# One launch of gated linear attention and a routed MoE: reordering queues of TensorE, ScalarE and VectorE

**Trace summary.** How to read it: one execution, slowest core, us unless ns; L and a number is a source line. 1 busy time by engine, 2 the same in 40 slices (tenths; PEclk the granted TensorE clock), 3 DMA queues, 4 the chain that set the end, 5 groups by cost and what they waited for, 6 DMA issues and landing times.

```text
span 226.7 us, 5526 instructions
## 1 busy us (share of the span) xinstructions
PE 192.6 (85%) x1912; PEld 146.0 (64%) x1912; DVE 141.1 (62%) x571; ACT 115.6 (51%) x347; POOL 92.3 (41%) x119
## 2 busy tenths in 40 slices
PE   2998898979797989874773998999999999886981
PEld 1967586858586767663663995665565666555871
DVE  0154678889989898997343434555455555224983
ACT  2377568585867868561314012655555555330221
POOL 8000000874737455474546550555545555500000
PEclk9999699999999999998898899999999999996999
DMA  5999999999999865121899106499996542259961
GB/s 151 331 379 266 245 197 276 420 388 411 407 393 414 333 206 192 53 84 46 299 417 411 64 0 185 124 278 395 402 406 228 159 136 74 90 176 425 420 243 59
DMA packets 22910, 57.70 MB, mean 255 GB/s; under 512 B 3622, under 2 KB 13547, under 8 KB 22755
## 3 DMA queue, kind: packets, MB, share of 16 engines
q1 hardware_dynamic: 17922, 42.24, 55.2%
q0 software_dynamic: 4960, 15.12, 17.9%
HBM read 36.56 MB, written 23.09 MB: 263 GB/s over the span
## 4 chain that ended last, share of the span: by engine, by line
PE 46%; DVE 25%; ACT 15%; DMA 7%; issue 4%; SPq 1%; DVEq 0%; POOLq 0%; POOL 0%
PE QK L450 10%; PE tB L450 8%; PE SC L450 6%; PE VO L450 5%; PE X L450 5%; DMA choice_rows<-soft,dest 4%; DVE w_r L931 4%; ACT w_r L740 4%; DVE w_r L1129 3%; PE PX L450 2%; PE tA L688 2%; PE tB L688 2%; PE SC L694 2%; DMA w_r<-choice_rows 2%; PE tA L450 2%
## 5 line engine op out<-in xcount | busy, mean ns | idle before, releaser
L419 POOL DMA_INDIRECT slot_rows<-rows,slot_u x48 | 48.0, 999 | 38.8 <-DVE rows L1040 26.5
L441 POOL DMA_INDIRECT choice_rows<-soft,dest x32 | 31.4, 980 | 33.4 <-DVE dest L1119 29.8
L450 PEld LDWEIGHTS QK<-spare,w_r 128*128 128x128 f32 x128 | 17.1, 209 | 0.6 <-DMA w_r<-in_wk 0.2
L450 PE MATMUL QK<-spare,w_r 128*128 128x128 f32 x128 | 17.4, 294 | 0.0
L740 ACT ACTIVATE w_r<-VO 64x128 f32<-64x128 f32 (+1 forms) x48 | 14.6, 305 | 0.5
L981 DVE SCALAR_TENSOR_TENSOR soft<-tB,soft 128x512 f32<-128x512 f32 x8 | 5.5, 682 | 13.5 <-ACT soft L785 13.5
L931 DVE COPY_PREDICATED w_r<-cst,SC 128x1024 f32<-128x1024 int32 x8 | 10.5, 1309 | 4.9 <-PE SC L450 4.4
L789 ACT ACTIVATE v_ln<-mvy,cst 128x1 f32<-128x1 f32 x8 | 2.4, 295 | 19.9 <-DVE mvy L942 19.9
L450 PE MATMUL QK<-w_r,Sst 128*64 128x192 f32 x112 | 12.2, 338 | 0.2 <-ACT Sst L740 0.2
L450 PE MATMUL SC<-sdT,sh_h 96*128 96x256 f32 x32 | 8.7, 393 | 3.8 <-DVE sh_h L1048 3.6
L450 PE MATMUL tB<-spare 128*128 128x128 f32 x64 | 11.1, 326 | 0.7 <-DMA wg<-in_wg 0.7
(11 more groups left out here) (165 smaller groups left out, 506.2 us busy)
## 6 DMA issues: line engine op xcount, KB each, us to landing
w_r<-in_experts SPq DMA_DIRECT2D x27, 640.0 KB, 8.4
w_r<-choice_rows SPq DMA_DIRECT2D x8, 768.0 KB, 9.3
slot_rows<-spare SPq DMA_DIRECT2D x1, 4512.0 KB, 29.5
late<-slot_rows SPq DMA_DIRECT2D x32, 141.0 KB, 3.0
spare<-in_experts SPq DMA_DIRECT2D x5, 640.0 KB, 13.1
choice_rows<-spare POOLq DMA_DIRECT2D x4, 768.0 KB, 12.1
choice_rows<-spare POOLq DMA_DIRECT2D x2, 1536.0 KB, 13.8
late<-in_x SPq DMA_DIRECT2D x1, 1024.0 KB, 9.4
```

The source lines that it names most:

```text
L419: pool.indirect_dma_start(slots, bass.IndirectOffsetOnAxis(ap=slot_u[m][:, k:k + 1], axis=0), rows[:, m, :], None, bounds_check=last_slot, ...
L441: pool.indirect_dma_start(parts, bass.IndirectOffsetOnAxis(ap=dest[q][:, :], axis=0), eo[q][:, :], None, bounds_check=last_part, oob_is_er ...
L450: return pe.matmul(o, a, b, start=start, stop=stop, skip_group_check=True)
```

**Starting point.**

| | before |
|---|---|
| median of 3 runs | 228.78 us (227.46 to 229.31) |
| profiled execution, own time | 228.51 us |
| its span | 226.7 us |
| granted TensorE clock, mean | 0.968 |
| TensorE matmul busy | 192.6 us (85%) |
| VectorE busy | 141.1 us (62%) |
| ScalarE busy | 115.6 us (51%) |
| GpSimd busy | 92.3 us (41%) |
| DMA | 57.70 MB, 255 GB/s mean |

**Task.**

```python
x = _layernorm(x + _L0_attn_ref(x, Wq, Wk, Wv, Wg1, Wg2, bg2, Wgate, norm_w, Wo))   # x: (2, 512, 256) f32
x = _layernorm(x + _L0_ffn_ref(x, gate_w, gate_up_proj, down_proj, shared_gate_w, shared_up_w, shared_down_w))

# attention: 16 heads of 16, chunks of 64 tokens, state S carried along the sequence
gk = log_sigmoid(x @ Wg1 @ Wg2 + bg2) / 16
G = cumsum(gk)                                   # inside each chunk
A = where(tril, (Q * exp(G - G[0]) * scale) @ (K * exp(G[0] - G)).T, 0)
o = (Q * scale * exp(G)) @ S + A @ V
S = S * exp(G[-1]) + (K * exp(G[-1] - G)).T @ V
o = o * rsqrt(mean(o * o) + eps) * norm_w * silu(x @ Wgate)      # per head
attn = o @ Wo

# feed-forward: 64 experts, 6 of them per token, 64 places per expert
scores = softmax(xf @ gate_w.T)
topk_w, topk_idx = top_k(scores, 6)
pos = place of the choice within its expert, in the order of tokens   # over 64: dropped
g, u = split(gathered @ gate_up_proj)
routed = scatter_add((silu(g) * u) @ down_proj * weight)
shared = silu(xf @ shared_gate_w.T) * (xf @ shared_up_w.T) @ shared_down_w.T
ffn = routed + shared
```

**Modification.** The order alone changes; no instruction is added, dropped or resized. On TensorE `attend` (the products of the masked scores with the values) goes ahead of `t_x1` (the transposes of the norm's output). In the last step all of `shared_in(0)` stands right behind `attend`, and `t_x1` and `logits` stand ahead of the rest; half of `shared_in(1)` moves from step 8 into step 7. In step 8 `count` goes ahead of `shared_step(1)`. On ScalarE `ev_logits` goes ahead of `spread_q` and `ev_low`, and in the last step `ev_x1` and `ev_logits` go ahead of `gate_in` and `rms` respectively. On VectorE `give_places` and `weigh` of the last tile go ahead of `shared_hidden(0)`.

```diff
--- before.py
+++ after.py
@@ -640,21 +640,20 @@
                     values(i + 1, 1 - par)
                     t_k(i + 1, 1 - par)
                     scores(i + 1, 1 - par)
-                if prev and not last and not after:
+                if now:
+                    attend(i, par)
+                if last:
+                    shared_in(0, range(SM))
+                if prev and not after:
                     t_x1(i - 1, 1 - par)
                 if now:
-                    attend(i, par)
                     attend_state(i, par)
-                if last:
-                    t_x1(i - 1, 1 - par)
-                    shared_in(0, range(0, 1))
-                if prev and not last and not after:
+                if prev and not after:
                     logits(i - 1, 1 - par)
                 if now:
                     mean_squares(i, par)
                 if last:
-                    logits(i - 1, 1 - par)
-                    shared_in(0, range(1, SM))
+                    shared_in(1, range(0, 1))
                 if alive(i + 2, NT):
                     low_rank(i + 2, par)
                     output_gate(i + 2, par)
@@ -667,12 +666,11 @@
                 if now:
                     out_proj(i, par)
                 if after:
-                    shared_in(1, range(0, 1))
+                    shared_in(1, range(1, SM))
                     t_x1(i - 1, 1 - par)
-                    shared_in(1, range(1, SM))
                     logits(i - 1, 1 - par)
+                    count(i - 1, 1 - par)
                     shared_step(1, False, True)
-                    count(i - 1, 1 - par)
             run_tiles(tile_step)
             for m in range(EARLY.start + 2, EARLY.stop + 1):
                 shared_step(m, m < EARLY.stop, True)
@@ -837,20 +835,17 @@
                     spread_q(i + 1, 1 - par)
                     ev_k(i + 1, 1 - par)
                     ev_v(i + 1, 1 - par)
-                if prev and not last:
+                if prev:
                     ev_x1(i - 1, 1 - par)
                 if now:
                     gate_in(i, par)
-                if last:
-                    ev_x1(i - 1, 1 - par)
-                    rms(i, par)
+                if prev:
+                    ev_logits(i - 1, 1 - par)
                 if nxt and not start:
                     spread_q(i + 1, 1 - par)
                 if alive(i + 2, NT):
                     ev_low(i + 2, par)
-                if prev:
-                    ev_logits(i - 1, 1 - par)
-                if now and not last:
+                if now:
                     rms(i, par)
                 if prev:
                     softmax(i - 1, 1 - par)
@@ -1084,12 +1079,11 @@
                     scaled(i, par)
                 if nxt:
                     causal(i + 1, 1 - par)
-                if after:
-                    shared_hidden(0)
                 if prev:
                     give_places(i - 1, 1 - par)
                     weigh(i - 1, 1 - par)
                 if after:
+                    shared_hidden(0)
                     shared_hidden(1)
             run_tiles(tile_step)
             run_shared(dve, shared_step, EARLY)
```

**Predicted.** The prediction took a serial chain over three engines as the bound, its gain in the last two steps: 3.4 us from the end of the tiles plus about 0.2 from ordinary steps, 228.78 - 3.6 = 225.2 us, range 224.0 to 226.9.

**Effect.** The edit saved 1.2% of the run time.

The changed kernel takes 226.38 us in the median (224.04 to 230.32, 20 runs) against 229.33 us before (226.66 to 235.2, 20 runs). The ratio is 0.9878, with a 95% interval from 0.9843 to 0.9914: faster by 1.2%, or about 2.8 us. The medians and ranges are those of all runs; every ratio here compares only the runs of each kernel that were not slow, which are those within 1.5% of its fastest.

A forecast was written before the change was run, and what follows sets the result against it.

The forecast's parts named there:

- step 7's idle on VectorE: Step 7, VectorE idle 3.20 us before the logits' copy: choice and serial chain to the last tile's norm move by 3.2 us.
- The ordinary steps: Seven steps before step 7: masked copy still waits for the scores' products, so 0 to 0.5 us gained together.
- Step 8's logits: Step 8, no shared products left between transposes and logits: an estimated 0.3 us more gained.
- The count and the places: Step 8, the count's products no longer stand behind the shared expert's first down product: another 0.7 us gained.
- the start of the down product: Step 8, shared expert's first down product waits for the last tile's places: about 119.9 instead of 122.61, 2.7 us earlier.
- The pairs to the end: After the shared work: TensorE reaches the pairs at about 134.0 instead of 137.50; pairs and final norm follow unchanged.
- The strongest way to the other side: Shared expert's stretch after 120: lower clock, 7 us more for 14, about 232 us; slower by over 1%: chance 0.03.
- The scatters: Last tile's six scatters, 1.29 us each, start near 120.5; slot rows there by about 131, not holding the pairs.

**Why the prediction was right about the gain and too high on its size.**

The forecast was 3.6 us less (225.2 us, range 224.0 to 226.9); 226.38 us against 229.33 us was measured, about 2.8 us less by the ratio. The time lies in the range and on the forecast side. The forecast's own ratio, 0.984, is the lower end of the measured interval (0.9843 to 0.9914), so the times alone hardly show that it was too high; the traces, one execution of each kernel, show which of its terms were.

In what follows a "y" is VectorE's first operation behind a tile's output projection: the stretch from the seventh y to the eighth is step 7, in which the last tile is attended and tile 6 is normed and routed, and step 8 comes behind it. "The choice" is VectorE's first operation on a tile's logits (MAX8). "The pairs" begin with TensorE's first product on slot rows.

**The main cause: step 7's idle on VectorE.** In the kernel before, VectorE idled 3.20 us in step 7 until the logits of tile 6 were copied, and the prediction said that the whole serial chain behind it, down to the last tile's norm, would move by 3.2 us. It nearly did: step 7 fell from 11.59 to 8.55 us, by 3.04. With the reorder of step 7 alone, and everything else as before, it took 8.56 us, and the kernel was at 0.9886 of the time before (0.982 to 0.9951), as with the whole change (0.9878). These are lines of the kernel before:

```profile
107.70 1.06 PE L450 MATMUL QK<-x1T_all,sgT 128*96 128x128 f32 x4
...
110.06 0.55 PE L450 MATMUL X<-gwT,x1T_all 128*128 128x64 f32 x4
...
110.76 0.42 ACT L750 ACTIVATE rs<-sq 128x256 f32<-128x256 f32 x1
...
111.08 0.21 ACT L740 ACTIVATE lg<-X 128x64 f32<-128x64 f32 x1
```

The logits' products (110.06) stood behind shared products and the mean squares on TensorE. They were done at 110.61, but ScalarE copied them only at 111.08, behind the two operations that make the last tile's rms out of those mean squares; the reorder takes the copy out from behind these as well. What the order on TensorE and the order on ScalarE bring by themselves was not measured. A part of what left the chain were slow products: before, the eight passes of the shared expert ahead of the mean squares took 1.70 us, in a stretch (105 to 110) with a granted clock of 0.66. In the changed kernel the same eight take 0.95 us right behind `attend`, at a clock of 1.00, in a gap where TensorE waited anyway.

**The ordinary steps: right.** The prediction gave the reorder of the ordinary steps, the seven ahead of step 7, 0 to 0.5 us, because VectorE's masked copy of the next tile's scores waits for TensorE's products of them whatever happens to the logits. The stretch from the first y to the seventh became 0.49 us shorter in the changed kernel, and 0.55 us with only the ordinary steps reordered, but it was 0.25 us shorter also with only step 7 reordered, so 0.24 to 0.30 us are left for the ordinary steps. They come in the last step of the six (11.30 us before, 10.97 in the changed kernel); from the second y to the sixth nothing moved (48.68 us before, 48.72 in the changed kernel). VectorE now sits idle ahead of that copy for 8.4 us in seven waits, where it was 4.4 us in three: what the earlier choice of experts saves is given back at the same wait.

**Step 8's logits: wrong.** The prediction took 0.3 us off because in step 8 no shared products stand between the transposes and the logits any more. Eighth y to the choice became 0.31 us longer instead. TensorE is now idle for 1.82 us ahead of the transposes, 0.47 us ahead of the logits and 2.24 us ahead of the count, and the granted clock, 1.00 from 110 to 120 before, was 0.79 from 110 to 115 and 0.50 from 115 to 120. The logits took 1.12 us instead of 0.56. How early the clock falls differs between profiles: with step 7 reordered alone, and in the changed kernel with the last tile's count and places put back, the same logits still ran at a full clock in 0.66 us and this stretch took 4.09 and 4.10 us, 0.15 less than before's 4.24. So the term is worth 0.15 us at best, and the clock decides on the rest; in both of those kernels it fell a little later, and the shared expert's first down product took 2.08 us as well. With eleven products whose results nobody reads put into these waits the clock stayed at 1.00 throughout, and the pairs started 2.76 us sooner than in the changed kernel. The page "TensorE: Matmul & The Clock Gate" of the Trainium skill, in its section "Why this matters for your kernels", warns against idle gaps between bursts of matmuls, as the clock drops to half after them; these traces agree in kind, with one stretch at 0.50.

**The count and the places: wrong.** Before, TensorE counted the last tile's choices behind the shared expert's first down product, and VectorE gave out their places behind the first shared product; the reorder puts both ahead. The prediction took 0.7 us off because the count no longer followed the down product. That product's own input is made by VectorE behind the places now, so its start moved from 3.28 to 4.70 us after the choice, 1.42 us later, of which the prediction had counted about 0.8; only 0.47 us came back behind it, because the down product and the shared products behind it ran in part at a low clock. With count and places put back into the changed kernel the pairs started 0.55 us sooner, but 0.45 of that lies ahead of the choice, where the order is the same in both, and the time did not change (0.9865 against 0.9878, each within 0.6% or less). So no gain of the earlier count and places shows.

**The sum.** From the seventh y to the pairs the prediction had 3.4 us; the traces have 1.78 (3.04 less in step 7, 0.31 and 1.42 more, 0.47 less). Of the 1.6 us between, 0.6 are the logits of step 8 (0.3 less forecast, 0.31 more measured), 0.6 the start of the down product (0.8 later forecast, 1.42 measured), 0.2 the count behind it (0.7 less forecast, 0.47 measured) and 0.2 step 7 (3.2 against 3.04).

**The pairs to the end: not unchanged.** The prediction had the pairs and the final norm follow unchanged. In the profile they took 90.79 us against 89.20, 1.59 us more, and the first y came 1.42 us earlier, where the prediction had nothing either; that the two nearly cancel is luck. Of the 1.59 us nothing lies in the pairs: from their start to the final sum's product at 202.21 it is 68.40 us, before 68.38. The first fourteen passes from there on took 6.14 us, before 4.57, as more of them ran at a low clock (0.66 from 200 to 210 in the changed kernel, before 0.66 from 205 to 210 alone). Whether the reorder brings this or chance does was not tried.

**The strongest way to the other side** was a low clock through the shared expert's stretch behind step 8, put at 7 us. It did happen, in small: the clock was 0.50 from 115 to 120 and 0.69 from 120 to 125, and was full behind that, when TensorE had worked without a gap since 119.39. Against the kernel with TensorE kept busy it cost 2.76 us. More than half of that is no loss against the kernel before, which had slow products of its own behind the first down product: at a full clock the stretch from it to the pairs took 12.61 us, before 14.89 us with 0.7 us for the count in it, which leaves 1.6.

**The scatters** of the last tile do not hold the pairs in the changed kernel, as forecast. Without the earlier places they do, by a little. Where the first scatter starts 10.8 us ahead of the pairs (before, with step 7 reordered alone, and with count and places put back), TensorE's load of the first pair's weights waits 0.44, 0.79 and 0.46 us for the slot rows; in the changed kernel it starts 14.0 us ahead and nothing waits. So the earlier places do take a wait off, which is small only while the low clock makes the shared work long. An estimate for the kernel with TensorE kept busy: with the places behind the shared product as before, the first scatter would start 7.4 us after the choice at 114.72 (as it does before) and the pairs 10.8 us later, at 132.9 instead of 131.52. This was not run.

**What to carry to other kernels.**

Where engines follow their own queues, look for a long idle on a serial chain whose releaser waits behind work that nobody needs yet; moving that work into an earlier wait of the same engine can be worth nearly the whole idle, here 3.0 of 3.2 us. Look at every engine on the way: here the logits stood behind other work on TensorE and their copy behind other work on ScalarE. Moving work out of a later stretch can leave TensorE idle there, and a low clock then stretches the products of the chain: count the idle that the reorder makes, and keep some independent products (even useless ones, here 1% of the time) in the gaps. When two consumers share one engine, putting one first delays the other by its whole serial chain; compare which of them the next stage really waits for. Look for that wait among the weight loads too: here a wait of 0.44 us for the slot rows showed there and not at the matmuls.

**What the runs showed of the hardware that was not expected.**

- Useless products can pay. Eleven products of 128x256 on TensorE raised the granted clock in the 15 us from 110 to 125 from 0.79, 0.50 and 0.69 to 1.00 throughout, and the stage ended 2.76 us sooner. The kernel ran at 0.9793 of the time before (0.9733 to 0.9854) instead of 0.9878 (0.9843 to 0.9914).
- The clock's dips move with small shifts. With only the ordinary steps reordered, the queues behind VectorE's first operation on the seventh tile's output projection were those of before, yet the stretch from there to the pairs of experts took 36.54 instead of 34.0 us, at 0.66 instead of 1.00 from 110 to 115.
- VectorE's first operation on the first tile's output projection came at 31.14 us in the profile of the kernel before, at a clock of 0.83 from 20 to 30, and at 29.62 to 30.21 us in the five others at a clock of 1.00, although the queues up to there are the same. One profile is not enough to credit such a stretch to a change.
- Pairs to the end took 88.8 to 89.4 us in three of the six profiles (before, ordinary steps alone, TensorE kept busy) and 90.6 to 91.0 us in the three others, with the same instructions in the same order. The difference is the clock at the final sum: its first fourteen passes, behind a wait of TensorE of 2.2 to 2.7 us, took 4.57 to 4.82 us in the first three and 5.79 to 6.14 us in the others. Whether the shift of the start brings this or chance does was not tried and stays open.
